# Gathering the AND blocks' first two pair tiles one block ahead, and loading the second fold slice before the last weight quarter

## The edit

The four AND blocks on GpSimd are written out (a loop held the last two before). `stage` is divided into two areas, used by turns; five smaller copies fill one area instead of two large ones. After parts 30 and 31 of a block (and, in block 1, after the cross-partition maximum that follows them) GpSimd stages the next block's indices and starts the table gathers of its pair tiles 0 and 1; ahead of parts 32 and 33 it waits for those and starts the gathers from `t_rows`. Block 0 does the same at its start as before. The order of work on the other engines is unchanged, but for SyncE's order of loads in the fold: the slice of fold group 1 is issued between weight quarters 2 and 3, and no longer after all the small loads.

```diff
@@ SyncE, fold groups @@
-                if n:
+                if n > 1:
                     sp.dma_start(fold_w[:, n % RING, :, :]..., w[n % KT]).then_inc(fold_in[n % RING], 16)
                 if n == 0:
...
-                    for q in range(1, KT // 2):
-                        weight_quarter(q)
+                    weight_quarter(1)
+                    weight_quarter(2)
+                    sp.dma_start(fold_w[:, 1, :, :]..., w2ta[1]).then_inc(fold_in[1], 16)
+                    weight_quarter(3)
                     sp.dma_start(small[:, :], smalls).then_inc(smalls_in, 16)
...
@@ GpSimd, AND blocks @@
+            def stage_block(i):
+                own, following, rest = and_stage(i)
+                here, ahead = slice(i * RT, (i + 1) * RT), slice((i + 1) * RT, (i + 2) * RT)
+                for n, c in enumerate((C_PX, C_PT)):
+                    pool.tensor_copy(own[:, :, 2 * n:2 * n + 2], idx[:, here, c + 2:c + 4]).then_inc(staged, 1)
+                    pool.tensor_copy(following[:, :, 2 * n:2 * n + 2], idx[:, ahead, c:c + 2]).then_inc(staged, 1)
+                pool.tensor_copy(rest, idx[:, here, C_REM:C_REM + PARTS]).then_inc(staged, 1)
+                hold(staged, 2 * BLOCKS + 1 + 5 * (i + 1))
+
+            def begin(i, n):
+                if i or n >= ROWS:
+                    b, q = (i, n - ROWS) if n >= ROWS else (i - 1, TILES_AND - ROWS + n)
+                    hold(taken, b * R_AND + R0_AND + PAIR_AT[q] + 1)
+                table_rows(pair_rows, n % ROWS, pair_index(i, n, 0))
+
+            def finish(i, n):
+                fresh_rows(pair_rows, n % ROWS, pair_index(i, n, 1), i * (16 * TILES_AND // ROWS) + 16 * (n // ROWS + 1))
...
-            def and_block(i, late=False):
-                hold(taken, i * R_AND + R0_AND)
-                hold(part_done, i * PARTS_BLOCK + 1)
-                pool.tensor_copy(stage[:, 0, :, :], idx[:, bass.ds(i * RT, RT), :]).then_inc(staged, 1)
-                pool.tensor_copy(stage[:, 1, :, :], idx[:, bass.ds(i * RT + RT, RT), :]).then_inc(staged, 1)
-                hold(staged, i * 2 + (2 * BLOCKS + 3))
...
-                begin(0)
-                begin(1)
-                finish(0)
-                finish(1)
+            def and_block(i):
                 for k in range(PARTS_BLOCK // PARTS_STEP):
                     if 1 <= k < TILES_AND - 1:
-                        finish(k + 1)
+                        finish(i, k + 1)
                     if k + 2 < TILES_AND:
-                        begin(k + 2)
+                        begin(i, k + 2)
+                    if k == TILES_AND and i + 1 < BLOCKS:
+                        finish(i + 1, 0)
+                        finish(i + 1, 1)
                     for p in range(k * PARTS_STEP, (k + 1) * PARTS_STEP):
                         add_part(i, p)
...
+                    if k == TILES_AND - 1 and i + 1 < BLOCKS:
+                        stage_block(i + 1)
+                        begin(i + 1, 0)
+                        begin(i + 1, 1)
+
+            hold(taken, R0_AND)
+            hold(part_done, 1)
+            stage_block(0)
+            begin(0, 0)
+            begin(0, 1)
+            finish(0, 0)
+            finish(0, 1)
+            for i in range(BLOCKS):
+                and_block(i)
```

More of the change, by code:

```diff
@@ L348, in _ @@
                     sp.dma_start(fields_f.bitcast(i32), fields.partition_broadcast(P)).then_inc(ints_in, 16)
-                    for q in range(1, KT // 2):
-                        weight_quarter(q)
+                    weight_quarter(1)
+                    weight_quarter(2)
+                    sp.dma_start(fold_w[:, 1, :, :].rearrange("p k m -> p (k m)"), w2ta[1]).then_inc(fold_in[1], 16)
+                    weight_quarter(3)
                     sp.dma_start(small[:, :], smalls).then_inc(smalls_in, 16)
@@ L500, in gather, with table_rows, fresh_rows @@
                                                bounds_check=bound, oob_is_err=False)
[L502 to L506, removed]
+            def table_rows(into, buf, index):
+                gather(into[buf], table, ALL_ROWS - 1, index).then_inc(x_in[buf], 16)
+            def fresh_rows(into, buf, index, landed):
                 hold(x_in[buf], landed)
-                gather(into[buf], t_rows, NOTS * B - 1,
-                       stage[:, tile // RT, tile % RT, C_PT + slot:C_PT + slot + 1]).then_inc(row_in[buf], 16)
+                gather(into[buf], t_rows, NOTS * B - 1, index).then_inc(row_in[buf], 16)
             def over_partitions(c, n, asked, i=None, per=0):
@@ L615, in _, with and_stage, pair_index @@
             hold(bias_out, 16)
+            def and_stage(i):
+                at = (i % 2) * RT * COLS
+                flat = stage[:, :, :, :].rearrange("p a t c -> p (a t c)")
+                own, following = (flat[:, at + n * 4 * RT:at + (n + 1) * 4 * RT].rearrange("p (t c) -> p t c", t=RT)
+                                  for n in range(2))
+                rest = flat[:, at + 8 * RT:at + (8 + PARTS) * RT].rearrange("p (t c) -> p t c", t=RT)
+                return own, following, rest
+            def stage_block(i):
[6 more added lines that the diff above has]
+                hold(staged, 2 * BLOCKS + 1 + 5 * (i + 1))
+            def pair_index(i, n, fresh):
+                column = 2 * fresh + n // RT % 2
+                return and_stage(i)[n // (2 * RT)][:, n % RT, column:column + 1]
+            def begin(i, n):
[5 more added lines that the diff above has]
+                fresh_rows(pair_rows, n % ROWS, pair_index(i, n, 1), i * (16 * TILES_AND // ROWS) + 16 * (n // ROWS + 1))
             def add_part(i, p):
@@ L625, in add_part @@
                 gather(parts[p % 2], source, rows_in - 1,
-                       stage[:, 0, t, C_REM + f:C_REM + f + 1]).then_inc(part_in[p % 2], 16)
+                       and_stage(i)[2][:, t, f:f + 1]).then_inc(part_in[p % 2], 16)
             def look_late(n):
@@ L664, in and_block @@
                         add_part(i, p)
-                    if late and k % 2 == 0 and k // 2 < LATE_EACH:
+                    if i < LATE_BLOCKS and k % 2 == 0 and k // 2 < LATE_EACH:
                         look_late(i * LATE_EACH + k // 2)
-                    if late and i == LATE_BLOCKS - 1 and k == LATE_ASK:
+                    if i == LATE_BLOCKS - 1 and k == LATE_ASK:
                         over_partitions(X_PREV, 1, 5 + 3 * NOTS * BLOCKS)
-            for n in range(LATE_BLOCKS):
-                and_block(n, late=True)
@@ L672, in _ @@
-            with pool.Fori(LATE_BLOCKS, BLOCKS) as i:
+                    if k == TILES_AND - 1 and i + 1 < BLOCKS:
[10 more added lines that the diff above has]
+            for i in range(BLOCKS):
                 and_block(i)
@@ L683, in _ @@
                 pool.tensor_copy(stage[:, 1, :, :], idx[:, bass.ds(i * RT + RT, RT), :]).then_inc(staged, 1)
-                hold(staged, i * 2 + (4 * BLOCKS + 3))
+                hold(staged, i * 2 + (7 * BLOCKS + 3))
                 for n in range(2 * RT):
                     hold(taken, i * R_OR + (R0_OR + max(n - 1, 0)))
-                    table_rows(or_rows, n % 2, RT + n % RT, 2 * AND_PAIRS + n // RT)
-                    fresh_rows(or_rows, n % 2, RT + n % RT, 2 * AND_PAIRS + n // RT, i * (16 * RT) + 16 * (used + n // 2 + 1))
+                    slot = 2 * AND_PAIRS + n // RT
+                    table_rows(or_rows, n % 2, stage[:, 1, n % RT, C_PX + slot:C_PX + slot + 1])
+                    fresh_rows(or_rows, n % 2, stage[:, 1, n % RT, C_PT + slot:C_PT + slot + 1],
+                               i * (16 * RT) + 16 * (used + n // 2 + 1))
         @block.tensor
```

## What the kernel has to compute

```python
x_not = jnp.take(e, not_idx, axis=1)                     # two NOT fields
t = jnp.tanh(relu(x_not @ Wn1 + bn1) @ Wn2 + bn2)
iv = e.at[:, not_idx, :].set(t)

def pair_fuse(pairs, W1, b1, W2, b2):
    v = jnp.concatenate([jnp.take(iv, pairs[:, 0], axis=1), jnp.take(iv, pairs[:, 1], axis=1)], axis=-1)
    return relu(v @ W1 + b1) @ W2 + b2

and_out = pair_fuse(and_pairs, Wa1, ba1, Wa2, ba2)       # two pairs
or_out = pair_fuse(or_pairs, Wo1, bo1, Wo2, bo2)         # one pair
z = (and_out.sum(1) + or_out.sum(1) + (iv of the unused fields).sum(1)) / count
h = relu(concatenate([z, dense_ctx], 1) @ W_top1 + b_top1)
y = relu(h @ W_top2 + b_top2) @ W_top3
```

## The kernel as it stood

| | before |
|---|---|
| median time | 2104.41 us (three runs, 2102.15 to 2104.64) |
| the profiled execution: its own time, span | 2104.62 us, 2102.8 us |
| TensorE (PE) busy | 2065.6 us, 98% |
| VectorE (DVE), ScalarE (ACT), GpSimd (POOL) busy | 49%, 25%, 30% |
| PE waits for transposed halves (`X<-halves`) | 17.0 us in 3 waits, longest 8.4 us |
| PE waits for weight quarters (`Wt<-in_wt`), for a fold slice (`X<-in_w2ta`) | 5.7 us in 2 waits, 4.0 us in 1 |
| mean granted TensorE clock | 0.995 of full speed |

### Its profile

The page is one execution under the profiler, slowest core; times in us unless marked ns, Lnnn a source line. Parts: engine busy times, 40 slices in busy tenths (PEclk is TensorE's granted clock), DMA queues, the critical chain, the costliest instruction groups (busy, mean ns, idle before and its releaser), DMA issues. The chain is left out here.

```text
span 2102.8 us, 25740 instructions
## 1 busy us (share of the span) xinstructions
PE 2065.6 (98%) x9184; PEld 928.4 (44%) x9184; DVE 1026.9 (49%) x1322; ACT 536.1 (25%) x634; POOL 624.0 (30%) x602
## 2 busy tenths in 40 slices
PE   8999999999999999999989998999999999999999
PEld 3444444444444444444434443444444444444443
DVE  7776756746756543565447445636651211212112
ACT  2642323323323331211212122113112211112211
POOL 0112232222322314553545355345431100101101
PEclk9999999999999999999999999999999999999999
DMA  8377567576575787783887378547966532715415
GB/s 345 103 199 222 158 232 214 174 250 180 190 226 166 222 228 218 166 189 111 149 160 173 100 158 158 107 130 168 231 185 193 118 96 49 145 40 108 104 30 100
DMA packets 417311, 341.29 MB, mean 162 GB/s; under 512 B 363576, under 2 KB 363960, under 8 KB 409292
## 3 DMA queue, kind: packets, MB, share of 16 engines
q1 hardware_dynamic: 333324, 169.43, 35.1%
q0 software_dynamic: 78336, 146.97, 24.2%
q10 hardware_dynamic: 5568, 23.76, 3.0%
HBM read 348.26 MB, written 50.43 MB: 190 GB/s over the span
## 5 line engine op out<-in xcount | busy, mean ns | idle before, releaser
L704 PE MATMUL mm<-X,W 128*128 128x512 f16 x5952 | 1293.8, 380 | 17.4 <-DMA X<-halves 17.0
L704 PEld LDWEIGHTS mm<-X,W 128*128 128x128 f16 x5952 | 582.9, 98 | 727.6 <-issue 30.7
L704 PE MATMUL mm<-W,Hb 128*128 128x512 f16 x1536 | 333.2, 379 | 2.7 <-DVE Hb L1409 2.7
L499 POOL DMA_INDIRECT rows<-in_table,stage x135 | 147.1, 1090 | 458.8 <-DVE X L1358 159.6
L1409 DVE TENSOR_TENSOR Hb<-tmp,Hb 128x512 f16<-128x512 f32 x128 | 88.4, 691 | 312.7 <-ACT tmp L1104 262.7
L704 PEld LDWEIGHTS mm<-W,Hb 128*128 128x128 f16 x1536 | 150.0, 98 | 184.6 <-DVE Hb L1409 4.0
L704 PE MATMUL mm<-Hb,Fw 128*128 128x512 f16 x768 | 169.4, 379 | 2.3 <-DVE Hb L1617 2.3
L1427 DVE SCALAR_TENSOR_TENSOR Wt<-rows,few,Wt 128x1024 f32<-128x1024 f32 x80 | 102.6, 1283 | 105.3 <-DMA rows<-in_table,stage 101.1
L499 POOL DMA_INDIRECT side<-in_table,stage x102 | 112.1, 1099 | 119.8 <-issue 94.3
L1427 DVE SCALAR_TENSOR_TENSOR Wt<-side,few,Wt 128x1024 f32<-128x1024 f32 x80 | 102.8, 1286 | 53.2 <-DMA side<-in_table,stage 43.7
L721 PE MATMUL mm<-Wt,X 128*128 128x512 f32 x256 | 114.2, 608 | 9.7 <-DMA Wt<-in_wt 5.7
(11 more groups left out here) (195 smaller groups left out, 1477.5 us busy)
## 6 DMA issues: line engine op xcount, KB each, us to landing
X<-in_pair_w SPq DMA_DIRECT2D x16, 1024.0 KB, 8.4
t_rows<-acc ACTq DMA_DIRECT2D x32, 512.0 KB
pair_split<-X SPq DMA_DIRECT2D x16, 1024.0 KB
W<-pair_split SPq DMA_DIRECT2D x16, 1024.0 KB, 7.5
W<-in_wn SPq DMA_DIRECT2D x2, 4096.0 KB, 20.0
Wt<-b_row POOLq DMA_DIRECT2D x16, 512.0 KB, 5.8
rem_split<-rows SPq DMA_DIRECT2D x12, 512.0 KB, 7.2
X<-in_w2to SPq DMA_DIRECT2D x8, 512.0 KB, 3.3
```

The lines of the kernel that those rows point to most:

```text
L499: return pool.indirect_dma_start(dst, None, source, bass.IndirectOffsetOnAxis(ap=index, axis=0), bounds_check=bound, oob_is_err=False)
L704: last = pe.matmul(bank, a(pa), b(pb), start=(n == 0), stop=(n == 3 * len(pairs) - 1 and not more))
```

## Measured

Change in run time: -0.44%.

With the change the kernel took 2088.99 us, the median of 20 executions (2083.22 to 2101.11). The kernel before, timed beside it as often, took 2099.72 us (2087.76 to 2110.6); its 2104.41 us of above was the median of the first three of those. The ratio is 0.9956, with a 95% interval of 0.9937 to 0.9976: between 5 and 13 us less, about 9 us in the middle. The profiled execution took 2091.38 us, with a span of 2089.5 us.

The account below looks back on a forecast made before the run. TensorE was taken to bound the kernel, stopping for late halves. The terms 7.5 + 1.7 + 4 - 0.3 gave about 13 us less, forecast as 12: 2092.4 us, range 2086 to 2100.

Parts of the forecast that it names:

- The time, 12 us less: Whole kernel: the terms sum to about 13 us less, forecast as 12; faster by over 0.2% given 0.85.
- The hand-over falls from 12.5 us to 1.4 us: VectorE, last split of block 0 to first of block 1: with tiles fetched ahead, some 1.4 us apart, 11 us sooner.
- At the end of block 0 the parts are held back 3 us, a net 8 us: GpSimd's staging, issues and landing wait ahead of parts 32 and 33 cost 3 us of the 11 us gained.
- In block 1 the parts are held back 6 to 8 us, a net 4 us: End of block 1: staging comes only behind the maximum, delaying parts 6 to 8 us; 4 us of 8.37 gained.
- The 7.54 us wait goes, some 4 us of the 8.37 stay: TensorE's waits for late halves: block 1's 7.54 us vanishes; of block 2's 8.37 us, a net 4 us is gained.
- A long wait costs about 1.7 us more than itself: TensorE: 360 matmuls took 79.58 us after the 7.54 us wait, 77.87 after the 1.06 us one; 1.7 us booked.
- Block 0's five copies add 0.3 us: Block 0's start on GpSimd: five copies were booked as a loss of 0.3 us.
- The fold: the wait belongs to group 2's slice, 0 us: TensorE's fold wait ending at 25.80 us is for group 2's slice, whose queue place stays; counted as 0 gain.

## Afterwards

### Why the prediction was right in its time, and where its steps missed

The main cause of the gain: the first two pair tiles of a block lie ready when the last split of the block before is done. That split hands over to the next block's first in 1.4 us instead of 12. GpSimd's extra work takes back a part: counted from the split before the last one, the first split of the next block came 4.0 us sooner in block 0 and 2.7 us in block 1, and TensorE waits less. With everything else of the change in place, but the gathers back at the start of the block, the kernel took 2103.87 us, a ratio of 1.0004 to the kernel before (0.9975 to 1.0032); with the change on GpSimd alone, timed beside it, 2091.96 us (0.9946, 0.9918 to 0.9975); with the fold's new order alone 2099.64 us (0.9985, the interval holds 1). When the hand-over was stretched to 17 us, the time rose to 2114.41 us (1.0082).

- *The time, 12 us less.* Measured: a ratio of 0.9956, about 9 us (5 to 13). The time of 2088.99 us lies inside the forecast range. That the sum came near owes something to luck: it booked 9.2 of its 13 us to a wait in block 1 that was 7.5 us in one profile and 0 to 2.4 us in three others, and too little to the wait in block 2 (below).
- *The hand-over falls from 12.5 us to 1.4 us.* It did: 1.4 us at the end of blocks 0, 1 and 2.
- *At the end of block 0 the parts are held back 3 us, a net 8 us.* This step failed. The last split came 36.3 us after the split of rest 2, where it had come after 29.2 us: 7 us, and the net from rest 2 to the first split was 41.7 - 37.7 = 4 us. The forecast gave no working for its 3 us. GpSimd was idle for 5.2 us there before, but five copies and four gathers stand in GpSimd's order ahead of part 32, 10.7 us from part 31 to part 32 instead of 6.2, and part 32 then took 3.9 us from issue to its addition (977.38 to 981.26) instead of 2.4 (964.42 to 966.80). The wait for the landing of the table rows is at most 0.66 us of that. With the two second gathers moved behind part 35 the distance between the two splits fell to 32.8 us.
- *In block 1 the parts are held back 6 to 8 us, a net 4 us.* The first half was right, 43.2 - 35.6 = 7.6 us; the net was 47.35 - 44.62 = 2.7 us.
- *The 7.54 us wait goes, some 4 us of the 8.37 stay.* This step failed too. In the profile both are gone, and that needs more than the net of 4 and 2.7 us. The step took the waits of one profile as fixed costs of a late hand-over. The four kernels that fetch nothing ahead (the kernel before, the fold's order alone, the gathers put back, the hand-over stretched) have one profile each: ahead of its pair matmuls, whatever the trace puts it down to, TensorE waited in block 1 for 7.5, 0.5, 0 and 2.4 us, so a wait of 7.54 us does not come with the late hand-over there, it is a draw; in block 2 for 8.7, 3.2, 7.6 and 9.4 us. In the three kernels with both gathers ahead it was 0.7 to 1.6 us in block 1 and 0 to 1.6 us in block 2. As far as one profile of each kernel can show it, the change took away the wait in block 2, of which the forecast let half stand.
- *What the draw is.* The 7.54 us wait came with splits of the block's second pair that took 68.6 us from the first to the eighth, and 57.0 to 62.5 us in block 1 of the seven other profiles. Most of the difference is the landing of one gather, that of pair tile 3 from the NOT results. Over the four blocks of all eight profiles it was issued less than 0.2 us ahead of the transposing DMA for tile 2 three times, and ScalarE then started on its rows 8.8 to 10.6 us after the issue; in the 29 other blocks it was 4.5 to 7.8 us. The three are the blocks with the longest way from first to eighth split (65.0, 66.9 and 68.6 us), and TensorE waits of 7.81, 7.06 and 7.54 us stand in them. That the two DMAs hinder each other fits this but is not shown: no run moved one of them alone.
- *A long wait costs about 1.7 us more than itself.* Right, and rather more: the 360 matmuls that took 77.87 us behind the short wait took 79.58 us behind the 7.54 us wait and 80.83 us behind the 8.37 us wait. In the profile of before, right behind the 8.37 us wait, the granted clock was 0.54 for 7 us, near the lower of the two levels, 1.2 GHz out of 2.4, and then 1.00; with two gaps gone it was 1.00 from 1071 to 1340 us in the profile after. Blocks 1 and 2 gave 10.5 and 11.8 us there, of which the vanished waits, with the small ones, are 8.3 and 8.7; the other 2 to 3 us each fit the clock. The Trainium skill, "TensorE: Matmul & The Clock Gate", section "Part 1: The HAM clock gate", says that an idle array is gated to 1.2 GHz and a busy one released to 2.4; the trace agrees, with 0.54 and 1.00.
- *Block 0's five copies add 0.3 us.* The wait there was 6 us longer in the profile, but not for the copies: of the five other kernels with the same code in block 0, four did not wait there at all and one waited 1.13 us. It is one of the three waits with the late gather of tile 3.
- *The fold: the wait belongs to group 2's slice, 0 us.* Right in its effect. The wait did stay with that slice. It ended 1.0 us sooner, and 0.7 us with the fold's order alone, which the forecast did not have; by the start of the AND blocks nothing of it was left (831.24 us before, 832.29 and 832.60 with the new order). Where it was lost stays open.

Windows of the kernel before, behind the 8.37 us wait: stretch, its length, busy time of each engine with matmuls counted, granted clock, share of DMA, GB/s.

```profile
1273.00:1280.00 7.00, 6.61 (x17) 2.43 (x18) 3.77 (x3) 0.16 (x1) 2.49 (x2) 0.54 0.18 46
1280.00:1290.00 10.00, 10.00 (x48) 4.54 (x47) 5.07 (x6) 1.77 (x2) 6.22 (x6) 1.00 1.10 207
```

And of the kernel after, the stretch in which blocks 1 and 2 used to wait:

```profile
1071.00:1340.00 269.00, 268.75 (x1245) 121.48 (x1246) 160.04 (x185) 59.37 (x67) 128.03 (x117) 1.00 0.68 147
```

17 matmuls in the first 7 us against 48 in the next 10: that is the price of a long gap beyond the gap.

### What to carry to other kernels

When an engine issues the gathers of two chains in one order, fetching ahead for one chain holds back the other by the issues that now stand in front of it: look for the place where that engine is idle anyway, and put a dependent second gather not right behind the first but where its data has long landed and the other chain has its next pieces asked for. Moving two such gathers back by four parts of 40 gave a measured ratio of 0.9923 against 0.9956, though those two intervals overlap. And before a wait in one profile is booked as a gain, see whether it is there in a second execution of the same code: here a wait of 7.5 us in one profile was 0.5 us in the profile of a kernel with the same code in that part.

### What the runs showed of the hardware that was not expected

- The spread. Of 56 executions of the kernel before, 54 took 2087.37 to 2116.92 us and two 2122.63 and 2125.04 us. The time from a block's first split to that of pair tile 7, a chain of gathers, landings and splits, took 54.2 to 68.6 us in the four blocks of the eight profiles, and 57.1 and 66.9 us in block 0 of two kernels with the same code there. In the three longest of these 32 chains (65.0 to 68.6 us) a gather was issued less than 0.2 us ahead of a transposing DMA, and its rows came into use only 8.8 to 10.6 us later; in the others it was 4.5 to 7.8 us.
- A copy of 8 int32 per partition on GpSimd took from 0.18 to 0.66 us within one burst (0.52, 0.65, 0.18 and 0.66 us, at the end of block 0 after the change), and GpSimd was 3.1 us on the way from the burst's start to the gather behind it, 1.1 us of it after the last copy.
- GpSimd's waits for landings add up. After the change, ahead of its second gathers into the pair buffers, until the table rows had landed (idle time in us, times):

```profile
  DMA Wt<-in_table,stage: 83.6, 33
```

That is 2.5 us for each of the 33 on average, in GpSimd's own order, with the next parts' gathers behind them; before the change it was 79.9 us in 32, and with the two second gathers two steps later 68.1 us in 25. The Trainium skill, "DMA: Bandwidth & Descriptors", section "Anatomy of one DMA — SWDGE (gpsimd) path", says that DMA engines do not wait on semaphores, and that the wait happens on the issuing sequencer before dispatch; the trace agrees, with the idle time of GpSimd in this line.
